# Second attention: first batch prepared within the drain of the local attention, scores in row groups, softmax divided after the values

### Which function is being tuned?

```python
# first attention (b = 8, 256 tokens of 128, 16 heads of 8): no softmax, rows divided by their norm
attn = dots / jnp.maximum(norm, EPS) * norm_g + norm_b
...
# six layers (16 heads of 64, windows of 32 with look-back) and their feed-forward
for i in range(DEPTH):
    x = attn_layer(shift_tokens(x), Wqkv[i], q_scale[i], k_scale[i], Wo[i]) + x
    x = ffn_layer(shift_tokens(x), ln_g[i], ln_b[i], W1[i], b1[i], W2[i], b2[i]) + x
...
# second attention (the part the change rewrites): H = 16 heads of HD = 8, on 8 batches of 256 tokens
q = heads_split(x @ Wq)
k = heads_split(x @ Wk)
v = heads_split(x @ Wv)
q = q * cos + _rotate_half(q) * sin
k = k * cos + _rotate_half(k) * sin
pos = jnp.arange(s, dtype=jnp.int32)
rel = pos[None, :] - pos[:, None]
buckets = _rel_pos_bucket(rel, NUM_BUCKETS, MAX_DISTANCE)
bias = rel_emb[buckets].transpose(2, 0, 1)[None]
scores = jnp.einsum('bhqd,bhkd->bhqk', q, k) / sqrt(HD) + bias
causal = jnp.tril(jnp.ones((s, s), dtype=bool))
scores = jnp.where(causal, scores, jnp.float32(-1000000000.0))
attn = jax.nn.softmax(scores, axis=-1)
ctx = jnp.einsum('bhqk,bhkd->bhqd', attn, v)
ctx = ctx.transpose(0, 2, 1, 3).reshape(b, s, d)
return ctx @ Wo
```

### What does the change do?

Stage 3 is rewritten. The first batch's `prepare` runs in the last two steps of the six layers' pipeline, for which the late norms get their own semaphores and the far halves of the norm buffers. The score bias lies in its own buffer, loaded after layer 0; the experts' second weights take its old place. Heads are taken as y, y+4, y+8, y+12; Q is masked within 32-row groups, and the four groups of PE rows write four banks. Bias addition and maximum are one DVE instruction per head, placed ahead of the norm work of its slot and one job ahead. The softmax is divided after the product with the values, once per batch, through transposed reciprocals. Batches follow each other with 12 slots each. ACT's copy of the transposed probabilities comes behind its exponentials; the masked Q of the next batch has a buffer of its own.

The diff, cut to its core (lines with only "..." leave something out):

```diff
-JOBS = [job for n in range(0, H, 4)
-        for job in ((0, range(n, n + 4)), (1, range(n, n + 2)), (1, range(n + 2, n + 4)))]
+JOBS = [job for y in range(4)
+        for job in ((0, range(y, H, 4)), (1, range(y, H // 2, 4)), (1, range(H // 2 + y, H, 4)))]
...
+        quad = ctx.enter_context(nc.psum_tensor("quad", [P, 4, 512], F32))
+        sbank, obank = quad[:, 0:2, :], quad[:, 2:4, :]
         bank += [sbank[:, 0, :], sbank[:, 1, :]]
-        obank = ctx.enter_context(nc.psum_tensor("obank", [P, 2, 512], F32))
...
+        bias = sb("bias", [P, H, S])
...
-        bias = [f[:, 0:PAIRS * S].rearrange("p (h t) -> p h t", h=PAIRS) for f in (kTf, tabf)]
+        mw2 = [f[:, 0:NE * EF // 2].rearrange("p (e c n) -> p e c n", e=NE // 2, c=4) for f in (kTf, tabf)]
...
+            sp.dma_start(bias[:, :, :], bass.AP(relu_dram.ap().tensor, 0, [[1, P], [384, H], [1, S]])).then_inc(rel_in, 16)
...
-            for half in range(2):
-                sp.dma_start(bias[half], bass.AP(relu_dram.ap().tensor, half * PAIRS * 384, [[1, P], [384, PAIRS], [1, S]]))\
-                    .then_inc(rel_in, 16)
...
+            def ln_mean_pe(src, w, u):
+                wait(pe, late_done, u)
+                nc.tensor.matmul(lnbank[:, 0:w], onesm, src, start=True, stop=True).then_inc(late_mean, 1)
...
+                    if not p0 and 3 <= 8 * (t - ITEMS) + s < 12:
+                        prepare(0, 8 * (t - ITEMS) + s - 3, LN_S3)
...
-            step(ITEMS, 0, False, True, True)
-            step(ITEMS + 1, 1, False, False, True)
...
-            def attend(b, odd, m):
-                if m < NJ:
-                    r, heads = JOBS[m]
+            def scores3(b, odd, y):
+                if y == 0:
+                    pe.wait_ge(s3["qk"], 2 * b + 2)
+                    pe.wait_ge(s3["qm"], b + 1)
+                wait(pe, s3["mx"], NJ * b + 3 * y)
+                for r in range(2):
                     w = P * (r + 1)
-                    if m == 0:
...
+                    for g in range(4):
+                        rows = slice(WIN * g, WIN * g + WIN)
+                        mm = nc.tensor.matmul(quad[:, g, P * r:P * r + w], qm[rows, odd, y, r * P:r * P + P],
+                                              s3k[odd][rows, 0:w], start=True, stop=True)
+                mm.then_inc(s3["full"], 1)
+            def turn3(n):
+                pe.wait_ge(s3["px"], n + 1)
+                wait(pe, s3["pts"], n)
+                for q in range(4):
+                    mm = nc.tensor.transpose(bank[2][:, q * P:q * P + P], s3px[n % 3][:, q * P:q * P + P], ident)
+                mm.then_inc(s3["ptf"], 1)
+            def placed(odd, kb, h):
+                lo = WIN * h + WIN - HD - HD * (h % 4)
+                return vs[:, odd, kb, :, :].rearrange("p h n -> p (h n)")[:, lo:lo + WIN]
+            def weigh3(n):
+                b, m = n // NJ, n % NJ
+                r, heads = JOBS[m]
+                y = m // 3
+                pe.wait_ge(s3["pts"], n + 1)
+                if m == 0:
+                    pe.wait_ge(s3["v"], b + 1)
+                    wait(pe, s3["ot"], b - 1)
+                lo = r * P
+                for kb in range(r + 1):
+                    for x, h in enumerate(heads):
+                        row, q = WIN * (h // 4), x * (r + 1) + kb
+                        mm = nc.tensor.matmul(bank[b % 2][row:row + WIN, lo:lo + P], placed(b % 2, kb, h),
+                                              pT[:, n % 2, q * P:q * P + P], start=(m == 0), stop=(y == 3 and kb == r),
+                                              skip_group_check=True)
+                mm.then_inc(s3["pv"], 1)
+            def spread_inverses(b):
+                pe.wait_ge(s3["rdb"], b + 1)
+                pe.wait_ge(s3["raw"], b + 1)
+                for r in range(2):
+                    mm = nc.tensor.transpose(bank[b % 2][:, r * P:r * P + P], rdw[:, b % 2, r * P:r * P + P], ident)
+                mm.then_inc(s3["rdw"], 1)
             def step3(b, odd, next_batch, batch_before):
                 u = 3 * b + (LN_S3 + 1)
-                for m in range(NJ + 3):
-                    attend(b, odd, m)
+                for m in range(NJ if next_batch else NJ + 4):
+                    n = NJ * b + m
+                    if 2 <= n <= NJ * B + 1:
+                        turn3(n - 2)
+                    if m in (2, 5, 8):
+                        scores3(b, odd, m // 3 + 1)
+                    if m == NJ - 1 and next_batch:
+                        scores3(b + 1, 1 - odd, 0)
+                    if 3 <= n <= NJ * B + 2:
+                        weigh3(n - 3)
                     if next_batch:
                         prepare(b + 1, m, u if batch_before else LN_S3 + 2)
                     if batch_before:
-                        finish(b - 1, m, u + 2 if next_batch else u, next_batch)
...
+                        finish(b - 1, m, u + 2 if next_batch else u)
+                    if m == 3 and batch_before:
+                        spread_inverses(b - 1)
+                    if m == 15:
+                        spread_inverses(b)
+            step(ITEMS, 0, False, True, True)
+            step(ITEMS + 1, 1, False, False, True)
+            pe.wait_ge(ld_wo3, 16)
+            scores3(0, 0, 0)
...
+            def take_turned3(n):
+                act.wait_ge(s3["ptf"], n + 1)
+                wait(act, s3["pv"], n - 1)
+                nc.scalar.copy(pT[:, n % 2, :], bank[2][:, :]).then_inc(s3["pts"], 1)
+            def exps3(b, m):
+                n = NJ * b + m
+                r, heads = JOBS[m]
+                w = P * (r + 1)
+                act.wait_ge(s3["mx"], n + 1)
+                wait(act, s3["ptf"], n - 2)
+                if m == 0:
+                    wait(act, s3["rdn"], b - 1)
+                for x, h in enumerate(heads):
+                    last = nc.scalar.activation(s3px[n % 3][:, x * w:x * w + w], s3sh[n % 3][:, x * w:x * w + w], ACT.Exp,
+                                                bias=mx[:, n % 3, x:x + 1], scale=-1.0,
+                                                accum_out=dn[:, b % 2, H * r + h:H * r + h + 1])
+                last.then_inc(s3["px"], 1)
+            def take_raw(b):
+                act.wait_ge(s3["pv"], NJ * b + NJ)
+                wait(act, s3["ot"], b)
+                nc.scalar.copy(s3raw.rearrange("p (r t) -> p r t", r=2),
+                               bank[b % 2][:, 0:S].rearrange("p (r t) -> p r t", r=2)[:, :, ::-1]).then_inc(s3["raw"], 1)
             def step3(b, odd, next_batch, batch_before):
                 u = 3 * b + (LN_S3 + 1)
-                for m in range(NJ + 3):
-                    attend(b, m)
+                for m in range(NJ if next_batch else NJ + 4):
+                    n = NJ * b + m
+                    if m < NJ:
+                        exps3(b, m)
+                    if batch_before:
+                        finish(b - 1, m - 1, u + 2 if next_batch else u)
                     if next_batch:
-                        prepare(b + 1, 1 - odd, m, u if batch_before else LN_S3 + 2)
...
+                        prepare(b + 1, 1 - odd, m - 1, u if batch_before else LN_S3 + 2)
+                    if m == 3 and batch_before:
+                        take_raw(b - 1)
+                    if m == 15:
+                        take_raw(b)
+                    if 2 <= n <= NJ * B + 1:
+                        take_turned3(n - 2)
...
+            def shift3(b, m):
+                n = NJ * b + m
+                r, heads = JOBS[m]
                 w = P * (r + 1)
-                dve.wait_ge(s3["full"], NJ * b + m + 1)
...
+                dve.wait_ge(s3["full"], 4 * b + m // 3 + 1)
+                wait(dve, s3["px"], n - 2)
+                for x, h in enumerate(heads):
+                    last = nc.vector.tensor_tensor_reduce(out=s3sh[n % 3][:, x * w:x * w + w], in0=quad[:, h // 4, P * r:P * r + w],
+                                                          in1=bias[:, h, S - w:S], scale=-1.0, scalar=3e38, op0=ALU.add,
+                                                          op1=ALU.min, accum_out=mx[:, n % 3, x:x + 1])
+                last.then_inc(s3["mx"], 1)
+            def invert(b):
+                dve.wait_ge(s3["px"], NJ * b + NJ)
+                nc.vector.reciprocal(rdn[:, b % 2, :], dn[:, b % 2, :]).then_inc(s3["rdn"], 1)
+                dve.wait_ge(s3["rdn"], b + 1)
+                wait(dve, s3["rdw"], b - 1)
+                nc.vector.tensor_copy(rdw[:, b % 2, :].rearrange("p (h d) -> p h d", d=HD),
+                                      rdn[:, b % 2, :].unsqueeze(2).broadcast_to([P, 2 * H, HD])).then_inc(s3["rdb"], 1)
+            def divide3(b):
+                dve.wait_ge(s3["rdw"], b + 1)
+                wait(dve, s3["y"], b)
+                tt(s3ot.rearrange("p (r t) -> p r t", r=2), s3raw.rearrange("p (r t) -> p r t", r=2),
+                   bank[b % 2][:, 0:S].rearrange("p (r t) -> p r t", r=2)[:, :, ::-1], ALU.mult).then_inc(s3["ot"], 1)
```

(118 more changed lines are left out.)

184 lines of the change are left out of this document (83 added, 101 removed).

### Where does the old version spend its time?

One profiled execution on the slowest core, in us unless ns is written; L12 is line 12 of the kernel. 1 busy time (PEld: TensorE's weight loads), 2 busy tenths in 40 slices (PEclk: granted clock), 3 DMA queues, 4 the chain that ended last, 5 costly groups with the idle time before them and its releaser, 6 DMA issues.

```text
span 2391.5 us, 81638 instructions
## 1 busy us (share of the span) xinstructions
PE 2271.0 (95%) x34944; PEld 1573.3 (66%) x34944; DVE 1760.3 (74%) x2707; ACT 1380.1 (58%) x2778; POOL 1595.7 (67%) x931
## 2 busy tenths in 40 slices
PE   7789999999999999999999999999987888889998
PEld 5456666666666666666666666666655666657776
DVE  3678888888888788878887888888846888853332
ACT  2256666666666666666666666666644666643442
POOL 1298888988898889888988888898833132201111
PEclk9799999999999999999999999999987999989999
DMA  4011112111221112211121112111121000000000
GB/s 116 3 38 36 32 34 67 44 34 31 60 53 33 32 36 60 52 32 36 44 59 40 36 32 61 49 37 32 33 77 48 1 1 2 1 1 1 5 5 9
DMA packets 77303, 83.91 MB, mean 35 GB/s; under 512 B 24964, under 2 KB 48786, under 8 KB 76946
## 3 DMA queue, kind: packets, MB, share of 16 engines
q1 hardware_dynamic: 76946, 78.70, 12.9%
HBM read 26.56 MB, written 1.07 MB: 12 GB/s over the span
## 4 chain that ended last, share of the span: by engine, by line
PE 63%; DVE 19%; issue 10%; ACT 5%; POOL 2%; SPq 0%; ACTq 0%; DMA 0%; POOLq 0%; DVEq 0%
PE bank L565 8%; PE bank L646 7%; PE bank L658 6%; DVE n L1288 5%; PE lnbank L586 4%; PE obank L635 4%; ACT qk L950 3%; PE bank L576 3%; PE obank L627 3%; PE sbank L602 3%; PE bank L666 3%; PE obank L612 3%; PE obank L868 2%; PE sbank L868 2%; PE sbank L791 2%
## 5 line engine op out<-in xcount | busy, mean ns | idle before, releaser
L1281 DVE TENSOR_TENSOR qk<-bank,tab 128x1024 f32<-128x1024 f32 x384 | 468.8, 1221 | 193.6 <-ACT qk L950 193.5
L1601 POOL TENSOR_TENSOR rn<-n2m,cst 128x16 f32<-128x16 f32 x192 | 562.5, 2930 | 16.0
L1597 POOL TENSOR_TENSOR qk<-qk 128x1024 f32<-128x1024 f32 x192 | 454.4, 2366 | 157.9 <-DVE qk L1281 157.9
L950 ACT ACTIVATE qk<-bank 128x512 f32<-128x512 f32 x384 | 226.9, 591 | 313.8 <-PE bank L565 313.8
L565 PE MATMUL bank<-wqk,xs 128*128 128x512 f32 x768 | 404.9, 609 | 1.4 <-ACT qT L968 0.7
L1605 POOL TENSOR_TENSOR qk<-qk,rn 128x1024 f32<-128x1024 f32 x192 | 365.1, 1902 | 28.2 <-POOL rn L1601 0.9
L576 PEld LDWEIGHTS bank<-cst,qk 128*128 128x128 f32 x1536 | 191.7, 141 | 215.1 <-issue 170.7
L576 PE MATMUL bank<-cst,qk 128*128 128x128 f32 x1536 | 232.3, 274 | 10.8 <-POOL qk L1605 10.7
L1288 DVE TENSOR_REDUCE n<-qk 128x16 f32<-128x1024 f32 x192 | 232.1, 1209 | 0.0
L1609 POOL TENSOR_TENSOR lnr<-lnv,cst 128x2 f32<-128x2 f32 (+1 forms) x76 | 54.2, 713 | 248.4 <-DVE lnv L1165 248.4
L586 PE MATMUL lnbank<-wv,xs 128*64 128x512 f32 x768 | 207.2, 618 | 0.0
(11 more groups left out here) (362 smaller groups left out, 4239.3 us busy)
## 6 DMA issues: line engine op xcount, KB each, us to landing
vp<-vp SPq DMA_DIRECT2D x672, 65.0 KB, 2.0
wqk<-in_L_ffn_Wqkv SPq DMA_DIRECT2D x24, 256.0 KB, 3.6
wv<-in_L_ffn_Wqkv SPq DMA_DIRECT2D x6, 512.0 KB, 4.2
wo<-in_L_ffn_Wo SPq DMA_DIRECT2D x6, 512.0 KB, 4.2
xs<-Z SPq DMA_DIRECT2D x48, 64.0 KB, 2.4
xs<-Z SPq DMA_DIRECT2D x48, 63.8 KB, 2.1
vp<-in_L_ffn_w SPq DMA_DIRECT2D x1, 2048.0 KB, 13.2
mw<-in_L_ffn_w SPq DMA_DIRECT2D x8, 256.0 KB, 6.8
```

Source lines behind the costliest of these rows:

```text
L1281: tt(qk[:, both, :].rearrange("p o (h d) -> p o h d", d=DH), heads(bank[c % 2][:, :]).unsqueeze(1).broadcast_to([P, 2, PAIRS, DH]), table. ...
L1597: tt(direct, direct, swapped, ALU.add).then_inc(sum_done, 1)
L1601: tt(rn[:, m % 2, :], n2m[:, :], const("mhalf"), ALU.pow).then_inc(rn_done, 1)
```

### How long did it take before?

| | us |
|---|---|
| time, median of 3 runs (2390.05 to 2390.89) | 2390.89 |
| the profiled execution: time / span | 2393.39 / 2391.5 |
| busy over the span: PE / DVE / ACT / POOL | 2271.0 / 1760.3 / 1380.1 / 1595.7 |
| busy from 1940 to 1980 (about one batch of stage 3): PE / DVE / ACT / POOL | 35.3 / 33.2 / 25.0 / 10.5 |
| busy from 1780 to 1810: PE / DVE / ACT / POOL | 18.4 / 7.0 / 2.3 / 6.3 |
| granted PE clock from 1780 to 1810 (three stretches of 10 us) | 0.50, 0.67, 0.50 |

### Faster or slower?

The kernel now needs 4.0% less time.

| | before | after |
|---|---|---|
| time, median (range) | 2390.5 us (2389.0 to 2390.9) | 2294.2 us (2292.0 to 2295.1) |
| ratio of the times | | 0.960 (95% interval 0.958 to 0.961) |
| profiled execution: time / span | 2393.4 / 2391.5 | 2292.0 / 2290.2 |
| first scores of the second attention | 1812.6 | 1798.6 |
| output projection of the last batch begins | 2124.9 | 2023.8 |

The kernel is 96 us faster; the two profiled spans are 101.3 us apart. The spans divide this: 14.0 us are gained up to the first scores, 87.1 us within the second attention (312.3 us become 225.2 us), 0.2 us behind it.

The account below looks back on a forecast made before the run. PE and DVE were taken to bound the second attention together. Batches at 30 us save 8 x 8.7 = 70 us and preparation in the drain 14: 2391 - 84 = 2307 us, range 2272 to 2342.

Parts of the forecast that it names:

- PE and DVE bound it together: Second attention of the kernel before: PE busy 35.3 and DVE 33.2 of 40 us, handing over score tile by score tile.
- DVE loses most: Second attention: add, maximum and division, 25.4 us a batch on DVE, become about 12.6 us plus one small division per batch.
- The fused addition and maximum at 1.05 us a job, 12.6 us a batch: DVE in the second attention: one fused add-and-maximum per job replaces separate steps of 0.689 and 0.686 us.
- PE's sum: PE per batch of the second attention: half of some 12.5 us of scores goes, about 24 us of other work stays.
- ACT keeps its 25 us: Second attention: ACT's work per batch was to stay at 25 us.
- the single set of banks and the chained norm steps: Second attention: scores wait in one four-bank set for the previous group's maxima; PE waits for norm steps through ACT and POOL.
- a batch takes 30 us: Second attention: a batch falls from 38.7 to 30 us, 8 x 8.7 = 70 us off over the batches.
- The drain gives 18 us and puts 4 back: 14 off: First batch's preparation moved into the drain before the second attention: 18 us out, perhaps 4 back, 14 us off.
- The other side: Second attention: score banks and norm steps stall PE and DVE in turn, 41 us a batch, 2405 us; slower given 0.03.

### Why was the prediction right, and which terms were off?

**The outcome.** 2307 us was predicted, in 2272 to 2342, faster with 0.94; 2294 us was measured. The main cause is that PE and DVE lost work in the second attention, in an order that lets them overlap. With score products over 128 rows and a division in each job put back into the changed kernel, it took 2386.4 us, 92 us more, and the second attention 316.2 us, where the kernel before has 312.3 and the changed one 225.2: the whole gain of that stage was gone. The new order, the fused addition and the running on of batches thus gained nothing there without those two cuts. The cuts in turn need the order for more than half of their gain: with the cut work kept and the old order of DVE and ACT put back, the kernel took 2340.9 us, 47 us more, and the stage 274.7 us, 37.6 of the 87.1 us gained.

**"PE and DVE bound it together."** Borne out. In one batch of the kernel before, the chain of waits ran over PE for 18.2 us and over DVE for 15.4 of 39.5. Leaving the division out of that kernel took 8.9 us of work from DVE in each batch, and seven batches fell from 39.5 to 36.5 us in the mean, with the chain then on PE for 26.0 us and on DVE for 4.2: with DVE relieved alone, PE holds.

**"DVE loses most."** Right as to work: DVE fell from 33.0 to 16.0 us a batch, PE from 34.0 to 24.1. In time PE's work weighed more: 128-row scores put back alone (7.0 us of PE's work a batch) cost 53 us, the division in each job alone (8.9 us of DVE's) 27 us. What the other 8 us of DVE's work, saved by adding and taking the maximum in one instruction, are worth in the changed kernel was not tested.

**The fused addition and maximum at 1.05 us a job, 12.6 us a batch.** Too high, and given without a working: a job of four heads took 0.93 us and one of two 0.77 us, 4 x 0.93 + 8 x 0.77 = 9.9 us a batch.

**PE's sum: "half of the scores' 12.5 us is taken away", about 24 us stay.** Both terms were mis-sized. The score products took 13.6 us in a batch of the kernel before and 3.8 us in the changed one, not some 6. PE's other work was 20.4 us before and 20.4 after, not 24. So PE's sum came to 30 us where 24.1 were measured. As to the overlap, a set of eight products took 2.64 us in the chain of waits with all 128 rows in the same kernel, and 0.91 us in row groups, 2.9 times less. The Trainium skill, page "TensorE: Matmul & The Clock Gate", section "Measured speedup vs the span model", gives 3.07 for four row tiles of K = 32 at 512 columns; the 2.9 measured here at 128 and 256 columns agrees roughly. The difference weighs in full, since the scores lie in the loop: 6.9 us more in four sets made a batch 6.9 us longer.

**"ACT keeps its 25 us; the single set of banks and the chained norm steps hold now; a batch takes 30 us."** The mechanism stands: at a score set in the middle of the stage DVE waited 1.32 us for the scores and ACT 1.21 us for the maxima. But the 30 us were PE's sum alone, with nothing added for these waits. A batch took 27.3 us, in which PE was busy for 24.1 and not busy for 3.2. A sum 6 us too high and waits put at nothing partly cancelled, so that the 30 came as close as it did is in part luck. ACT does 22.1 us of work and comes closest after PE. The second attention gained 87 us, where 70 were forecast; the batch of 38.7 us that the forecast started from was also a short one, the mean being 39.5.

**"The drain gives 18 us and puts 4 back: 14 off."** Right. The first scores came 14.0 us earlier, the feed-forward ending 3.7 us later than in the kernel before. With the preparation put back behind the drain, the first scores came 17.4 us behind the feed-forward and the time was 12.3 us higher; measured against that run the drain paid 5.6 us.

**The other side.** Stalls of PE and DVE in turn, 3.4 us a job and 41 us a batch, were named as the way to 2405 us. It did not occur, but little stood between: with DVE's additions placed behind the norm work, all else as changed, the norm steps and the additions waited for each other through ACT, the batches in the middle of the stage took 41 us and the kernel 2384.6 us. Part of that loss, at most 42.5 of 91.3 us in the stage, came with a lower clock of PE.

### What carries over to other kernels?

Where two engines hand over to each other, relieving one alone can bring little: leaving out a quarter of DVE's work in the kernel before brought 20 us. Put one part of a change back at a time, and then both: here they cost 53 and 27 us alone and 92 together. In a pipeline with engines in fixed order, put what feeds the loop ahead of side work that waits for other engines, and give it a lead of one job; with DVE and ACT in the old order the cut work paid less than half. The orders of the engines belong together: moving DVE's alone (90 us lost) was worse than moving DVE's and ACT's back (47 us lost).

### What did the runs show of the hardware?

A stalling order also lowered PE's clock: with the same products, the kernel with DVE's additions behind the norm work was granted 0.79 and 0.83 in two batches, and some score sets took 1.67 us there where the changed kernel, granted 1.00, needs 0.94. Its timeline shows what PE did before such a stretch:

```profile
1904.91 0.67 PE L449 MATMUL lnbank<-aoT,cst 128*128 128x256 f32 x2 [0.88 <-ACT aoT L1113]
...
1908.21 0.61 PE L455 MATMUL lnbank<-cst,lnsq 128*128 128x2 f32 x4 [1.58 <-ACT lnsq L957]
...
1909.90 1.67 PE L810 MATMUL quad<-qk 32*128 32x128 f32 x16 [0.50 <-DVE mx L1517]
```

PE had stood 0.88, 1.58 and 0.50 us in front of ACT and DVE. The clock around it (columns: stretch and its us, then busy us of PE, PEld, DVE, ACT and POOL, granted clock, DMA share, GB/s):

```profile
1900.00:1904.00 4.00, 3.33 (x42) 2.30 (x42) 1.55 (x12) 2.92 (x12) 0.00 (x0) 1.00 0.00 0
1904.00:1909.90 5.90, 2.94 (x27) 2.05 (x23) 2.00 (x10) 3.27 (x12) 0.70 (x1) 0.96 0.01 3
1909.90:1914.00 4.10, 4.10 (x34) 2.67 (x35) 0.74 (x2) 1.45 (x5) 0.00 (x0) 0.50 0.00 0
```

Part of the batch thus ran at the lower of the two levels, 1.2 GHz instead of 2.4. That fits what the Trainium skill says in "TensorE: Matmul & The Clock Gate", section "What's actually happening", that activity is what releases the throttle. Here the waits for other engines cost more than their own length: the score set behind them took 0.73 us longer.

The changed kernel's timeline shows how the fused addition and maximum, with its accumulator, follow each other:

```profile
1882.56 0.29 DVE L1517 CUSTOM_DVE_ANT_0 sh<-quad,bias 128x128 f32<-128x128 f32 x1 [1.32 <-PE quad L810]
1882.77 0.08 DVE L1517 DVE_READ_ACCUMULATOR2_ANT mx<- 128x1 f32 x1
1882.77 0.28 DVE L1517 CUSTOM_DVE_ANT_0 sh<-quad,bias 128x128 f32<-128x128 f32 x1
...
1884.25 0.42 DVE L1517 CUSTOM_DVE_ANT_0 sh<-quad,bias 128x256 f32<-128x256 f32 x1
...
1884.59 0.42 DVE L1517 CUSTOM_DVE_ANT_0 sh<-quad,bias 128x256 f32<-128x256 f32 x1
```

One took 0.42 us for 256 elements and 0.29 us for 128, and the next one started 0.34 and 0.21 us after it had started. The 0.08 us read of the accumulator started together with the next addition and cost no time of its own. For 512 elements the separate addition and maximum of the kernel before took 0.69 us each.
